# Attention and feed-forward layer: value products issued for two groups of key blocks at a time, after every second group of scores

## The edit

TensorE's order is changed in the attention. Behind the scores of an even group g it now issues the values of g - 2 and of g - 1, and behind the scores of an odd group none; the last two groups of a head follow the first scores of the next head, and those of the last head come at the end. Instructions, tiles, buffers and all waits stay as they are.

```diff
-                        if g > 0:
+                        if g > 0 and g % 2 == 0:
+                            values(h, u, g - 2)
                             values(h, u, g - 1)
-                        elif not is_first(h):
+                        elif g == 0 and not is_first(h):
+                            values(h - 1, 1 - u, NQ - 2)
                             values(h - 1, 1 - u, NQ - 1)
...
                 heads(pe, head)
+                values(H - 1, 1, NQ - 2)
                 values(H - 1, 1, NQ - 1)
```

## The program it belongs to

```python
def _L0_attn_ref(x, w_q, b_q, w_k, b_k, w_v, b_v, w_o, b_o):
    q = split_heads(x @ w_q + b_q, D_K)          # 16 heads, D_K = D_V = 16
    k = split_heads(x @ w_k + b_k, D_K)
    v = split_heads(x @ w_v + b_v, D_V)
    scores = jnp.einsum('bhsd,bhtd->bhst', q, k) * scale
    causal = jnp.triu(jnp.ones((S, S), dtype=bool), k=1)
    scores = jnp.where(causal, -jnp.inf, scores)
    attn = jax.nn.softmax(scores, axis=-1)
    out = jnp.einsum('bhst,bhtd->bhsd', attn, v)
    out = out.transpose(0, 2, 1, 3).reshape(B, S, N_HEADS * D_V)
    return out @ w_o + b_o

x = x + _layernorm(_L0_attn_ref(_layernorm(x), ...))
x = x + _layernorm(_L0_ffn_ref(_layernorm(x), ...))
```

## Baseline

| what | value |
|---|---|
| time, median of 3 runs (lowest to highest) | 2680.23 us (2679.71 to 2681.24) |
| span of the profiled execution | 2678.0 us |
| TensorE products busy | 2546.5 us, 95% of the span |
| VectorE busy | 1928.1 us, 72% |
| ScalarE busy | 1406.4 us, 53% |
| L771 scores, 2304 instructions | 929.4 us, mean 414 ns |
| L729 products for the maxima, 2304 | 870.0 us, mean 401 ns |
| L752 products with the values, 4608 | 594.0 us, mean 570 ns |
| L649 reductions on VectorE, 2176 | 1279.7 us, mean 638 ns |
| L616 exponentials on ScalarE, 2304 | 1124.0 us, mean 565 ns |

### Its profile

The page is one execution under the profiler, slowest core; times in us unless marked ns, Lnnn a source line. Parts: engine busy times, 40 slices in busy tenths (PEclk is TensorE's granted clock), DMA queues, the critical chain, the costliest instruction groups (busy, mean ns, idle before and its releaser), DMA issues. The chain is left out here.

```text
span 2678.0 us, 46735 instructions
## 1 busy us (share of the span) xinstructions
PE 2546.5 (95%) x12866; PEld 1548.7 (58%) x12866; DVE 1928.1 (72%) x4321; ACT 1406.4 (53%) x2729; POOL 169.3 (6%) x524
## 2 busy tenths in 40 slices
PE   6799999999999999999999999999889998999998
PEld 3445555555555545545545554554377887877887
DVE  7598887788878878878778887887365464556544
ACT  2206666666666666666666666666633333323332
POOL 3000100101001001010010100100100000000000
PEclk9959999999999999999999999999999998999999
DMA  5967303213032030330312303110000110010000
GB/s 183 261 226 225 45 1 45 28 19 45 1 46 31 15 46 2 44 46 1 45 16 31 45 1 46 26 21 6 21 26 23 33 32 10 25 33 31 11 1 17
DMA packets 61012, 121.21 MB, mean 45 GB/s; under 512 B 10000, under 2 KB 41232, under 8 KB 57872
## 3 DMA queue, kind: packets, MB, share of 16 engines
q1 hardware_dynamic: 60736, 117.72, 20.8%
HBM read 83.09 MB, written 45.35 MB: 48 GB/s over the span
## 5 line engine op out<-in xcount | busy, mean ns | idle before, releaser
L649 DVE TENSOR_REDUCE a_part_max<-ps 128x1 f32<-128x512 f32 (+3 forms) x2176 | 1279.7, 638 | 327.2 <-PE ps L729 324.0
L616 ACT ACTIVATE a_probs<-ps 128x512 f32<-128x512 f32 (+3 forms) x2304 | 1124.0, 565 | 665.0 <-PE ps L771 664.1
L771 PE MATMUL ps<-q_stack,k_stack 128*128 128x512 f32 (+3 forms) x2304 | 929.4, 414 | 28.4 <-issue 19.8
L729 PE MATMUL ps<-k_stack,q_stack 112*128 112x512 f32 (+3 forms) x2304 | 870.0, 401 | 21.2 <-DMA k_stack<-qk_parts 18.7
L771 PEld LDWEIGHTS ps<-q_stack,k_stack 128*128 128x128 f32 x2304 | 431.3, 190 | 586.1 <-ACT a_probs L616 494.8
L752 PE MATMUL ps<-a_probs,a_v 128*32 128x512 f32 (+3 forms) x4608 | 594.0, 570 | 0.0
L729 PEld LDWEIGHTS ps<-k_stack,q_stack 112*128 112x128 f32 x2304 | 448.7, 196 | 132.7 <-DVE a_part_max L649 28.4
L1152 PE MATMUL ps<-q_stack,ffn_h 128*128 128x512 f32 x1024 | 400.6, 391 | 0.0
L1152 PE MATMUL ps<-k_stack,ffn_h 128*128 128x512 f32 x1024 | 398.7, 389 | 0.0
L593 POOL TENSOR_SCALAR_AFFINE_SELECT a_probs<-a_probs 128x128 f32<-128x128 f32 x512 | 146.9, 292 | 1759.9 <-ACT a_probs L616 1756.9
L1152 PEld LDWEIGHTS ps<-q_stack,ffn_h 128*128 128x128 f32 x1024 | 192.3, 188 | 40.0
(11 more groups left out here) (83 smaller groups left out, 1124.1 us busy)
## 6 DMA issues: line engine op xcount, KB each, us to landing
q_stack<-qk_parts SPq DMA_DIRECT2D x60, 256.0 KB, 10.8
k_stack<-qk_parts SPq DMA_DIRECT2D x60, 256.0 KB, 12.5
qk_parts<-p_hi SPq DMA_DIRECT2D x8, 1024.0 KB, 4.2
qk_parts<-p_lo SPq DMA_DIRECT2D x8, 1024.0 KB, 6.6
v_rows<-p_vst SPq DMA_DIRECT2D x8, 1024.0 KB, 7.8
a_v<-v_rows SPq DMA_DIRECT2D x16, 512.0 KB, 17.7
ffn_h<-raw_h SPq DMA_DIRECT2D x2, 4096.0 KB, 22.0
p_xin<-in_x SPq DMA_DIRECT2D x8, 512.0 KB, 8.2
```

What stands on the lines that cost most here:

```text
L616: nc.scalar.activation(probs[:, n % N_PROBS, c0:TOK], ps[:, PSUM_SCORES + n % N_SCORES, c0:TOK], ACT.Exp, scale=SCALE).then_inc(probs_made, 1)
L649: last = nc.vector.tensor_reduce(part_max[:, sb_, t0 // TOK:t0 // TOK + 1], ps[:, bank, col:col + w - on], AX.X, ALU.max)
L729: mm = nc.tensor.matmul(ps[:, bank, col:col + w], q_st[0:K_MAX, sb_ * P:(sb_ + 1) * P], k_st[0:K_MAX, t0:t0 + w], start=True, stop=True)
L771: nc.tensor.matmul(ps[:, PSUM_SCORES + n % N_SCORES, c0:TOK], k_st[:, kb * P:(kb + 1) * P], q_st[:, j * TOK + c0:(j + 1) * TOK], start=Tru ...
```

## On the chip

The kernel now needs 3.8% more time.

The changed kernel takes 2781.66 us (median of 5 runs, 2770.79 to 2786.83) against 2680.43 us before: a ratio of 1.0375 with a 95% interval of 1.0355 to 1.0395. It is slower, by 101 us; 45 us were forecast. The profiled execution has a span of 2769.1 us, 91 more than before.

A forecast was written before the change was run, and what follows sets the result against it. TensorE sets the pace in attention, but VectorE limits the longer runs of maxima; +36 us for full pairs, about 10 gained at head ends and perhaps 20 more lost sum to +45 us: 2725 us, between 2665 and 2785.

The forecast's parts named there:

- A switch between scores and values costs TensorE time, so that a pair without other waits takes 5.8 us instead of 6.12: Attention, TensorE: each score/value change costs some 0.2 us; halving them would save 0.3 us for each of 288 pairs.
- The second group of values in a row takes 0.87 us: Attention pair, TensorE: values issued straight behind other values add 0.87 us, estimated from eight overlapping products in 1.07 us.
- Eight products for maxima in a row run out of three banks, and the eighth waits for the fifth reduction: Attention pair: VectorE's reductions take 0.605 us each, products come every 0.47; the eighth product starts at 4.06 us, not 3.6.
- A pair then takes 6.26 us, 0.14 more than before: Attention, two groups with VectorE's waits counted: 4.06 + 0.33 + 1.00 + 0.87 = 6.26 us.
- Full pairs lose 36 us, masked blocks 20 more, and the ends of heads gain 10: Attention total: 256 fully loaded pairs +36 us, 32 pairs at head ends gain about 10, masked blocks and narrow scores +20.
- The turn of the loop: TensorE's jump back to the start of the loop over heads: the prediction had no term and no size for it.
- The other side: Attention, strongest case for faster: TensorE hardly waits for VectorE, all 288 pairs gain 0.3 us, 2590 us; chance of faster 0.18.

## Looking back

### Why the prediction was right in its direction and wrong in its size

The kernel got 101 us slower, and two causes make that up.

The larger one is a second stop of TensorE at each turn of the loop over heads, where the program jumps back to the loop's start. The change moves one group of values from ahead of the loop to behind it; that pulled the loop's first instructions back in the program, until a border of two 16 KB pieces of program lay right behind the loop's start (its place is inferred: one weight load got through between the two stops). At a turn TensorE then has to wait for two pieces, and the second shares the DMA engines with the loads of the next head's queries and keys. TensorE stood still at six turns for 73.1 us instead of 19.8: 53 us. This does not come from the order of the values: with 24 semaphore increments put ahead of the loop the changed kernel took 2724.9 us, 57 less, with stops of 3.3 to 4.1 us, and the kernel with the old order took 2720.6 us, 37 more than before, with 232 increments ahead of its loop. When the loads of queries and keys began four scores later, the second stop shrank from 7.7 to 8.8 us to 2.5 to 3.0 us, and the changed kernel, without increments, took 2737.1 us.

The other cause is the forecast one, 42 us: VectorE cannot empty the three banks of the maxima as fast as eight products in a row fill them. The changed kernel with short stops (2724.9 us) takes 1.0150 times as long as the kernel before beside it (2683.4 us; 1.0133 to 1.0167). Step by step:

- *A switch between scores and values costs TensorE time, so that a pair without other waits takes 5.8 us instead of 6.12.* Right in the cause and in the 5.8 us: with the reductions for the maxima taken over half of their columns the median pair took 5.78 us, and the change made the kernel 61 us faster (2599.7 against 2661.2 us). That is 0.21 us for each of 288 pairs and not 0.3, as the median pair of the old order took 6.03 us and not 6.12.
- *The second group of values in a row takes 0.87 us.* Right: 16 products took 1.92 us where 8 took 1.07, 0.85 more.
- *Eight products for maxima in a row run out of three banks, and the eighth waits for the fifth reduction.* Right: in the pair looked at, the weight loads of the fifth to the seventh wait for VectorE and come 0.60 us apart. In the heads, between 250 and 1790 us, the waits for plain reductions came to 183.5 us, where the list of the kernel before has none, and those for masked blocks to 38.7 us from 8.2.
- *A pair then takes 6.26 us, 0.14 more than before.* Near in the difference, too high in both times: the median of 287 pairs rose from 6.03 to 6.19 us.
- *Full pairs lose 36 us, masked blocks 20 more, and the ends of heads gain 10.* The sum of 45 us was near the 42 measured, in part by luck. By the 18 places of a pair in its head, the profiled execution of the changed kernel spent 20 us more than that of the kernel before in nine places (144 pairs, 0.14 us each) and 24 us more in six others, where most of the masked blocks of the maxima lie: 44 and not 56. In the two places ahead of the last one, at the ends of heads, it gained 2 us and not 10. The last place, with the turns, lost 51 us.
- *The turn of the loop.* This is the step that failed. The sum had no term for it, although the kernel before already stood still there for 3 to 3.6 us six times, and although the change moves instructions across the loop. The missing term is 53 us. That 2782 us still lies under the 2785 us at the upper end of the stated range is luck: over half of the loss has a cause that the prediction did not have.
- *The other side*, that TensorE hardly waits for VectorE and gains 0.3 us a pair, did not come about; it is what the halved reductions bring, less about a third of its gain.

53 and 42 make 95 of the 101 us. The rest lies within the 16 us by which runs of the changed kernel differ from each other.

### What to carry to other kernels

Merging short bursts of one engine's work saves switches, but each burst of the other kind gets as long again: look at how many buffers its consumer has, and whether the consumer's pace over the longer burst, not over the period, still fits. A change that adds or takes instructions ahead of a loop moves the loop in the program; where a loop turns while large transfers start, compare the idle time at its turns before comparing the orders, and try a shift of some tens of instructions before giving an order up. Transfers that are not urgent can start some instructions behind a turn.

### What the runs showed of the hardware that was not expected

A turn of TensorE's loop cost one stop of 3.0 to 4.5 us in the four kernels without a second stop: the one before, the changed one with 24 increments ahead of its loop, and both kinds with halved reductions. In the changed kernel, with a border of two pieces of program right behind the loop's start (inferred), the cost was 11.5 to 12.7 us, and 6.3 to 6.9 us when the loads of queries and keys began later. A 16 KB piece that the turn waits for shares the DMA engines with data, so large loads begun at the turn lengthen the stop. The granted clock over one pass of the loop was 0.97 with the long stops and 0.99 without (the third number from the end of a row of the windows, behind the busy times; the changed kernel first, then the one with 24 increments):

```profile
1005.59:1238.42 232.83, 218.21 (x1161) 113.53 (x1160) 172.57 (x416) 143.44 (x292) 18.49 (x64) 0.97 0.19 27
```

```profile
983.37:1207.23 223.86, 218.03 (x1160) 113.39 (x1161) 172.57 (x416) 143.38 (x292) 18.37 (x64) 0.99 0.20 28
```

TensorE's products are busy for 218 us in both passes. Of the 9 us between the passes 8.8 are the stop that each of them ends with, 12.65 us and 3.83. Inside a long stop of the changed kernel, from 1461.9 to 1466.9 us with no product at work, the granted clock was 0.50, the lower of its two levels (1.2 GHz).
